# More slots for weight sums and key copies, and keys ahead of values in the first head group

### What is the reference?

```python
x = x + _layernorm(attn(_layernorm(x)))      # attn: scores = q k^T * SCALE * gamma**dist * causal
                                             #       out = (layernorm(scores v) * silu(x wg^T)) wo^T
x = x + _layernorm(ffn(_layernorm(x)))

def weight_quant(w):
    scale = 1.0 / jnp.clip(jnp.mean(jnp.abs(w)), EPS)
    wq = jnp.clip(jnp.round(w * scale), -1.0, 1.0) / scale
    return w + jax.lax.stop_gradient(wq - w)
```

### What was edited?

The sums get seven buffers in the prefix (three and four more in room that the own blocks use later) and eight in the own part (three and five more in the room of `xt`, `xnb` after the norms are over). `kp` gets six buffers in place of two. In prefix group 0 the value block of a tile comes four tiles after its key block, and the transposes of the next tile stand ahead of the key block. Slab 0 is loaded once the first tile has landed, slab 1 once slab 0 has landed, slabs 2 and 3 after a key block and a value block of group 0; before, all four were issued at the start. The two sets of buffers bring a few waits at the border between prefix and own part.

```diff
-    def b_pref(g, t):
-        return 2 * (g * NT + t)
+    LAG = 4
+    ORDER = []
+    for t0 in range(NT + LAG):
+        if t0 < NT:
+            ORDER.append(("k", 0, t0))
+        if t0 >= LAG:
+            ORDER.append(("v", 0, t0 - LAG))
+    for g0 in range(1, NG):
+        for t0 in range(NT):
+            ORDER += [("k", g0, t0), ("v", g0, t0)]
...
-        kp = [sbt("kp%d" % i, [128, 512], BF16) for i in range(2)]
+        kp = [sbt("kp%d" % i, [128, 512], BF16) for i in range(6)]
         vp = [sbt("vp%d" % i, [128, 512], BF16) for i in range(2)]
+        ms_pre = mst + [sbt("msp%d" % i, [128, 1024]) for i in range(4)]
+
+        cursor = xt_at
+        ms_own = mst + [sbt("mso%d" % i, [128, 1024]) for i in range(5)]
...
             def load_sum(i):
+                back = 7 if i < SUM_U0 else 8
                 if i == 0:
                     sync.wait_ge(const_rdy, 1)
-                if i >= 3:
-                    if (i - 3) % 2 == 0:
-                        sync.wait_ge(ms_dve, (i - 3) // 2 + 1)
+                if i == SUM_U0:
+                    sync.wait_ge(ms_dve, SUM_U0 // 2)
+                    sync.wait_ge(ms_act, SUM_U0 // 2)
+                if i == SUM_U0 + 3:
+                    sync.wait_ge(xn_rdy, 2 * NT)
+                    sync.wait_ge(tr_rdy, 4 * NT)
+                if i >= back and not SUM_U0 <= i < SUM_U0 + 8:
+                    if (i - back) % 2 == 0:
+                        sync.wait_ge(ms_dve, (i - back) // 2 + 1)
                     else:
-                        sync.wait_ge(ms_act, (i - 3) // 2 + 1)
-                sync.dma_start(out=mst[i % 3][:, :], in_=sum_src(i)).then_inc(ms_in[i % 3], 16)
+                        sync.wait_ge(ms_act, (i - back) // 2 + 1)
+                slot, landed, _ = sum_slot(i)
+                sync.dma_start(out=slot[:, :], in_=sum_src(i)).then_inc(landed, 16)
...
+            pool.wait_ge(x_in[0], 16)
             load_slab(0)
-            load_slab(1)
...
-            r = 2
+            pool.wait_ge(slab_in[0], 16)
+            load_slab(1)
+            pool.wait_ge(blk_done, b_k(0, 10))
+            load_slab(2)
+            pool.wait_ge(blk_done, b_v(0, 9))
+            load_slab(3)
+            r = 4
...
(VectorE)
-            for g in range(NG):
+            for t in range(NT + LAG):
+                if t + 2 < NT:
+                    ln_stats(t + 2)
+                if t + 1 < NT:
+                    ln_norm(t + 1)
+                if t >= LAG:
+                    v_prefix(0, t - LAG)
+            for g in range(1, NG):
...
(ScalarE, k_prefix)
-                if n >= 2:
-                    scalar.wait_ge(kv_used, n - 1)
-                scalar.copy(out=kp[n % 2][:, :], in_=bank[b % 3]).then_inc(act_ev, 1)
+                if n >= 6:
+                    scalar.wait_ge(kv_used, n - 5)
+                scalar.copy(out=kp[n % 6][:, :], in_=bank[b % 3]).then_inc(act_ev, 1)
...
(TensorE)
             ln_transpose(0)
-            for g in range(NG):
+            for t in range(NT + LAG):
+                if t + 1 < NT:
+                    ln_transpose(t + 1)
+                if t < NT:
+                    pe.wait_ge(tr_out, 2 * (t + 1))
+                    block_(b_k(0, t), t)
+                if t >= LAG:
+                    block_(b_v(0, t - LAG), t - LAG)
+                if t > LAG:
+                    state(0, t - LAG - 1)
+            for g in range(1, NG):
                 for t in range(NT):
-                    b = b_pref(g, t)
-                    if g == 0:
-                        pe.wait_ge(tr_out, 2 * (t + 1))
-                    block_(b, t)
-                    if g == 0 and t + 1 < NT:
-                        ln_transpose(t + 1)
-                    block_(b + 1, t)
+                    block_(b_k(g, t), t)
+                    block_(b_v(g, t), t)
```

More of the change, by code:

```diff
@@ L109, in build_program, with b_k, b_v @@
              + [("wg", g) for g in range(NG)] + [("wo", g) for g in range(NG)])
-    def b_pref(g, t):
-        return 2 * (g * NT + t)
+    LAG = 4
[8 more added lines that the diff above has]
+            ORDER += [("k", g0, t0), ("v", g0, t0)]
+    PLACE = {key: i for i, key in enumerate(ORDER)}
+    def b_k(g, t):
+        return PLACE["k", g, t]
+    def b_v(g, t):
+        return PLACE["v", g, t]
     B_OWN = 2 * NG * NT
@@ L125, in on_dve @@
         if b < B_OWN:
-            return b % 2 == 1
+            return ORDER[b][0] == "v"
         return b < B_G and (b - B_OWN) % 12 >= 8
@@ L135, in slab_of @@
         if b < B_OWN:
-            return 2 * (b // 2 // NT) + b % 2
+            return 2 * ORDER[b][1] + (ORDER[b][0] == "v")
         if b < B_G:
@@ L219, in build_program @@
         slab = [sbt("slab%d" % i, [128, FC * 512], BF16) for i in range(4)]
+        xt_at = cursor
         xt = [sbt("xt%d" % i, [128, D]) for i in range(2)]
@@ L238, in build_program @@
         att_end = cursor
-        cursor = qkv_at + 8192
-        kp = [sbt("kp%d" % i, [128, 512], BF16) for i in range(2)]
+        cursor = qkv_at
+        kp = [sbt("kp%d" % i, [128, 512], BF16) for i in range(6)]
         vp = [sbt("vp%d" % i, [128, 512], BF16) for i in range(2)]
+        ms_pre = mst + [sbt("msp%d" % i, [128, 1024]) for i in range(4)]
+        cursor = xt_at
+        ms_own = mst + [sbt("mso%d" % i, [128, 1024]) for i in range(5)]
         cursor = ms_at
@@ L367, in build_program @@
         y_st = [sem("y_st%d" % i) for i in range(3)]
-        ms_in = [sem("ms_in%d" % i) for i in range(3)]
+        ms_pin = [sem("ms_pin%d" % i) for i in range(7)]
+        ms_oin = [sem("ms_oin%d" % i) for i in range(8)]
         ms_dve = sem("ms_dve")
@@ L429, in build_program, with sum_slot @@
         out_st = [sem("out_st0"), sem("out_st1")]
+        def sum_slot(i):
+            if i < SUM_U0:
+                return ms_pre[i % 7], ms_pin[i % 7], i // 7 + 1
+            j = i - SUM_U0
+            return ms_own[j % 8], ms_oin[j % 8], j // 8 + 1
         def store_g(pool, i):
@@ L751, in v_prefix @@
             def v_prefix(g, t):
-                b, n = b_pref(g, t) + 1, g * NT + t
+                b, n = b_v(g, t), g * NT + t
                 vector.wait_ge(blk_done, b + 1)
@@ L766, in sums @@
                     if i % 2 == 0:
-                        vector.wait_ge(ms_in[i % 3], 16 * (i // 3 + 1))
-                        vector.tensor_reduce(out=a_(sum_col(i)), in_=mst[i % 3][:, :], axis=AX.X, op=ALU.add,
+                        slot, landed, count = sum_slot(i)
+                        vector.wait_ge(landed, 16 * count)
+                        vector.tensor_reduce(out=a_(sum_col(i)), in_=slot[:, :], axis=AX.X, op=ALU.add,
                                              apply_absolute_value=True).then_inc(ms_dve, 1)
@@ L775, in _ @@
             ln_norm(0)
-            for g in range(NG):
-                for t in range(NT):
-                    if g == 0:
[L779 to L782, removed]
+            for t in range(NT + LAG):
[6 more added lines that the diff above has]
+            for g in range(1, NG):
+                for t in range(NT):
                     if g == 2 and t == NT - 1:
@@ L802, in v_own @@
                         vector.wait_ge(kv_used, NG * NT)
+                        vector.wait_ge(ms_act, SUM_U0 // 2)
                     g = u // 4
@@ L1173, in k_prefix @@
             def k_prefix(g, t):
-                b, n = b_pref(g, t), g * NT + t
+                b, n = b_k(g, t), g * NT + t
                 scalar.wait_ge(blk_done, b + 1)
-                if n >= 2:
-                    scalar.wait_ge(kv_used, n - 1)
-                scalar.copy(out=kp[n % 2][:, :], in_=bank[b % 3]).then_inc(act_ev, 1)
+                if n >= 6:
+                    scalar.wait_ge(kv_used, n - 5)
+                scalar.copy(out=kp[n % 6][:, :], in_=bank[b % 3]).then_inc(act_ev, 1)
             def sums(pieces):
@@ L1182, in sums @@
                     if i % 2 == 1:
-                        scalar.wait_ge(ms_in[i % 3], 16 * (i // 3 + 1))
-                        scalar.activation(out=mst[i % 3][:, :], in_=mst[i % 3][:, :], func=AF.Abs,
+                        slot, landed, count = sum_slot(i)
+                        scalar.wait_ge(landed, 16 * count)
+                        scalar.activation(out=slot[:, :], in_=slot[:, :], func=AF.Abs,
                                           accum_out=a_(sum_col(i))).then_inc(ms_act, 1)
@@ L1194, in _ @@
             ln_out(0)
-            for g in range(NG):
+            for t in range(NT):
+                if t + 2 < NT:
+                    ln_root(t + 2)
+                if t + 1 < NT:
+                    ln_out(t + 1)
+                k_prefix(0, t)
+            for g in range(1, NG):
                 for t in range(NT):
-                    if g == 0 and t + 2 < NT:
-                        ln_root(t + 2)
                     if g == 2 and t == NT - 1:
@@ L1203, in _ @@
                     k_prefix(g, t)
-                    if g == 0 and t + 1 < NT:
```

(12 more changed lines are left out.)

### What did one profiled run look like?

How to read it: one execution, slowest core, us unless ns; L and a number is a source line. 1 busy time by engine, 2 the same in 40 slices (tenths; PEclk the granted TensorE clock), 3 DMA queues, 4 the chain that set the end, 5 groups by cost and what they waited for, 6 DMA issues and landing times.

```text
span 5240.7 us, 61092 instructions; the slowest of 8 cores (5195.0 to 5240.7 us)
## 1 busy us (share of the span) xinstructions
PE 4538.2 (87%) x22290; PEld 2103.5 (40%) x22290; DVE 2477.9 (47%) x2787; ACT 1393.9 (27%) x2129; POOL 395.4 (8%) x605
## 2 busy tenths in 40 slices
PE   4888898988979688398997988888999989999995
PEld 2444444444534344143342433333444434444442
DVE  3323433443431488355668358853345633438411
ACT  2222223333333244365653433001110001110000
POOL 0000000000011000022222322000000000000000
PEclk8999999999989899699998999999999999999997
DMA  6587347667578644599985887233222332222442
GB/s 140 142 220 205 115 134 182 175 181 186 173 191 233 194 167 177 184 327 325 328 274 167 255 212 215 69 67 117 77 73 91 83 117 73 74 76 73 98 129 85
DMA packets 180292, 838.67 MB, mean 160 GB/s; under 512 B 23072, under 2 KB 23072, under 8 KB 158752
## 3 DMA queue, kind: packets, MB, share of 16 engines
q1 hardware_dynamic: 122544, 572.58, 35.5%
q0 software_dynamic: 57456, 262.20, 18.5%
HBM read 784.34 MB, written 109.07 MB: 170 GB/s over the span
## 4 chain that ended last, share of the span: by engine, by line
PE 58%; DMA 25%; DVE 11%; issue 3%; ACT 2%; POOL 0%; DVEq 0%; POOLq 0%; SPq 0%; ACTq 0%
PE PA L1411 17%; PE PA L1614 11%; PE PA L1608 11%; DMA tgu_s<-ring 9%; PE PA L1639 8%; DMA mst<-wgu 4%; PE PB L1639 4%; DMA mst<-wd 2%; DVE ot L1007 2%; PE PT L1639 2%; PE PS L1639 2%; DMA out<-x2h 2%; DMA xt<-x_own 2%; DVE cols L734 1%; DMA xt<-x_pref 1%
## 5 line engine op out<-in xcount | busy, mean ns | idle before, releaser
L1608 PE MATMUL PA<-xq,ring 128*128 128x512 bf16 x4096 | 932.3, 381 | 82.0 <-DVE ring L1094 76.8
L1411 PE MATMUL PA<-slab,X 128*128 128x512 bf16 x4096 | 942.8, 390 | 41.9 <-ACT kp L1178 25.9
L1614 PE MATMUL PA<-xq,ring 128*128 128x512 bf16 x4096 | 947.1, 385 | 0.0
L1608 PEld LDWEIGHTS PA<-xq,ring 128*128 128x128 fp8e4 x4096 | 400.7, 98 | 574.6 <-issue 100.9
L1411 PEld LDWEIGHTS PA<-slab,X 128*128 128x128 bf16 x4096 | 404.1, 100 | 523.4 <-issue 93.4
L1614 PEld LDWEIGHTS PA<-xq,ring 128*128 128x128 fp8e4 x4096 | 405.9, 99 | 493.5 <-issue 30.9
L1639 PE MATMUL PA<-ring,reg 128*128 128x512 fp8e4 x2048 | 453.2, 384 | 27.5 <-DMA ring<-td_s 25.2
L1411 PE MATMUL PA<-X,slab 128*128 128x512 bf16 x2048 | 458.0, 381 | 0.0
L768 DVE TENSOR_REDUCE acols<-mst 128x1 f32<-128x1024 f32 x192 | 230.8, 1213 | 421.4 <-DMA mst<-wd 211.5
L1354 ACT ACTIVATE sg<-sg 128x512 f32<-128x512 f32 x256 | 160.7, 628 | 983.4 <-DVE sg L1120 983.2
L1120 DVE TENSOR_TENSOR sg<-PA,SBG 128x512 f32<-128x512 f32 x256 | 176.5, 690 | 395.3 <-PE PA L1608 395.1
(11 more groups left out here) (176 smaller groups left out, 3867.8 us busy)
## 6 DMA issues: line engine op xcount, KB each, us to landing
mst<-wgu SPq DMA_DIRECT2D x256, 512.0 KB, 5.5
stg<-wgu SPq DMA_DIRECT2D x64, 2048.0 KB, 23.0
ring<-tgu_s SPq DMA_DIRECT2D x192, 512.0 KB, 3.3
mst<-wd SPq DMA_DIRECT2D x128, 512.0 KB, 5.8
tds<-wd POOLq DMA_DIRECT2D x128, 512.0 KB, 6.5
ring<-td_s SPq DMA_DIRECT2D x128, 512.0 KB, 3.3
xt<-x_own SPq DMA_DIRECT2D x32, 1024.0 KB, 5.1
tgu_s<-ring POOLq DMA_DIRECT2D x64, 512.0 KB, 15.5
```

Of the source, the lines that this page charges most:

```text
L1411: m = pe.matmul(out=bank[b % 3], lhsT=lhsT, rhs=rhs, start=(k == 0), stop=(k == FC - 1), skip_group_check=True)
L1608: m = pe.matmul(out=psg, lhsT=wt[:, k * 128:(k + 1) * 128], rhs=xs[:, k * G:(k + 1) * G], start=(k == 0), stop=(k == FC - 1), skip_group_c ...
L1614: m = pe.matmul(out=psu, lhsT=wt[:, D + k * 128:D + (k + 1) * 128], rhs=xs[:, k * G:(k + 1) * G], start=(k == 0), stop=(k == FC - 1), skip ...
```

### What were the times without the change?

| what | value |
|---|---|
| median of 3 runs | 5261.6 us (5248.47, 5261.6, 5468.45) |
| the profiled execution | 5242.22 us |
| its span, slowest core | 5240.7 us |
| busy in the span | PE 87%, DVE 47%, ACT 27%, POOL 8% |
| chain that ended last | PE 58%, DMA 25%, DVE 11%, issue 3%, ACT 2% |
| of it DMA mst<-wgu and mst<-wd | 4% and 2% |
| PE busy, 216 to 350 us | 127.82 of 134 us |
| PE busy, 350 to 382 us | 17.76 of 32 us |
| PE busy, 788 to 1000, 1000 to 1211, 1211 to 1424 us | 189.04, 188.84, 189.65 us |
| PE busy, 1424 to 1636 us | 178.85 of 212 us |
| PE busy, 1636 to 1756 us | 105.07 of 120 us, DMA share 0.86 |

### Did it help?

New time over old: 0.9898, so faster.

The kernel became faster by 1.0%: the ratio of the times after to before is 0.9898, 95% interval 0.9877 to 0.9919. The medians are 5198 us against 5259 us, 60 us apart; by the ratio the gain is some 54 us (1.02% of 5259). The profiled execution of after has a span of 5206.2 us, that of before 5240.7 us. The latter is on the low side of its timed runs (5247.91 to 5268.59 us), the former on the high side of its own (most of them 5195 to 5208 us), so the two traces show only 35 of the 54 us.

The account below looks back on a forecast made before the run. TensorE was taken to set the attention part's time, stopping when DVE and ACT wait for weight pieces. Slots win 115 us, the first group loses 35: 80 less on 5262, about 5180; predicted 5175 us, range 5115 to 5235.

Parts of the forecast that it names:

- The prefix sums: Prefix groups 1 and 2: more slots win back half of the 50 us of waits for weight pieces, 25 us less.
- The own blocks: Own part: slots let sums run on during slab loads, winning 20 of about 23 us lost per group, 80 us.
- The gate blocks: Gate part: the DMA engines are nearly full there, so the slots win only 10 us.
- The first group: Prefix's first head group: loop 35 us and tail 17 us more, tiles starting about 17 us earlier; net 35 us more.
- The loop: First group, norm to norm: key block before the value block DVE waits for costs some 3.5 us a tile, 35 us.
- the tiles started earlier: Start of the first group: loading slab 0 alone lets the first tiles start about 17 us earlier.
- The tail of eight blocks: End of the first group: after the last norm eight blocks remain in place of three, 17 us more.
- The way to the other side: Slabs hold most DMA time; sums recover a third, about 40 us, first group loses 52 us: 5275 us, no faster.

### Why the kernel gained 1.0% and not more

The main cause of the measured gain is the number of buffers for the weight sums. With three of them and the rest of the change kept, the kernel took 5298.57 to 5312.75 us, ratio 1.0075 to the kernel before; with seven and eight, ratio 0.9898. The part that worked against it is the new order in the first head group: with the key block put back ahead of the transposes the ratio was 0.9811. The two together make most of the 1.0%: by the ratios the slots are worth 94 us (20 of them in output projection and feed-forward, which they do not touch), and all else together costs 40 us, as much as the first head group lost (39 us).

The prediction said 5175 us (5115 to 5235) from a sum of 115 us won by the slots and 35 us lost in the first group, with 0.62 on a change within 2%. The time, about 5200 us, lies in the range, on the side forecast; the gain of 54 us is about two thirds of the 80 us of the sum, and one of its terms was mis-sized most.

- **The prefix sums, 25 us, as half of two waits of together 50 us.** Prefix groups 1 to 3 fell by 22 us (431.3 to 408.9). The size is right, in part by luck: the 19.08 and 30.57 us were flights of loads, and TensorE's own idle time in those two places was 6.2 and 14.2 us (134 - 127.82, 32 - 17.76). With three slots and the rest of the change kept these groups took 424.7 us, so the slots gave 16 us and the rest of the change 7.
- **The own blocks, 20 us of 23 at each of four head groups, 80 us.** This is the term that was mis-sized most. The own part fell by 47 us (835.7 to 789.1), 12 us a group. The reading of the wait was right: when the slabs of the own and gate parts were cut to half their bytes and all else was left alone, the own part took 736.5 us without a gap on TensorE. What was taken too lightly is how far the pieces are starved, and for how long. While three slabs were in flight, 49 us, they held 76.6% of the DMA engines' time and the pieces 19.5%, 51 GB/s where 160 are needed; in the kernel before, with three slots, it was 20.8%, 57 GB/s. Slots do not change this division, they only store pieces ahead. By these figures (an estimate) the pieces fall 5.3 MB short in 49 us, ten of 0.524 MB, and eight slots hold at most eight: ten us of TensorE's time were idle between 846 and 884 us. With five slots the own part took 807.5 us.
- **The gate blocks, 10 us.** They fell by 9 us (247.5 to 238.5), and with three slots they took 247.9 us. Right.
- **The first group, 35 us worse.** It became 39 us worse, from 229.2 to 268.4 us, and the mechanism was the one stated: the key block stood in the loop norm, transposes, value block, eviction. With the key block ahead of the transposes most turns of the loop took 10.3 us again and the group ended at 219.7 us. That 39 is so near 35 is luck, as two terms were off in opposite directions. The loop was to cost 35 us over ten tiles; by the medians of the cores it cost 49 us (15.7 us a tile against 10.8; before, a turn took 10.3 us on three cores, and 11.2 us at a granted clock of 0.81 on four). Of the 5.8 us between one turn at 16.1 us and one at 10.3 us the key block itself is 3.45 us; 1.66 us more are matmuls and 0.81 us transposes at the lower clock (32 matmuls in 8.73 us where 7.07 is usual, 16 transposes in 1.86 us where 1.05 is), to which the clock fell while TensorE idled 5.5 to 5.7 us in a turn. The granted clock was 0.82 from 84 to 234 us, a mix of the two levels of 1.2 and 2.4 GHz. Against this the tiles started earlier than the 17 us predicted: the sixth norm came 26 us earlier (79.0 against 105.3 us, medians), 20 of them by the one by one loading and 6 because no value block waits for the second slab. The tail of eight blocks in place of three cost 16.5 us (32.4 against 15.9), 17 predicted.
- **The way to the other side,** that slabs take most of the DMA engines however many pieces are waiting and the sums recover only a third, was true as to the share, which stayed at a fifth (20.8% and 19.5%). The slots recovered 74 us all the same (with three of them and the rest kept, prefix, own and gate blocks took 16, 49 and 9 us longer), two thirds of the 115 us expected, since a store helps even where the share is fixed.

That the clock falls with idle time is told in the Trainium skill, "TensorE: Matmul & The Clock Gate", section "What's actually happening": the array runs at half or at full rate by how busy it has lately been. The trace agrees: the same 16 transposes took 1.86 us after 5.72 us of idle time and 1.05 us after 2.09 us.

The lag of four tiles by itself neither won nor lost: without it, and with the key block in its old place, the ratio was 0.9791, and group 0 ended at 218.0 us against 219.7 us with it. The lag trades 15 us of value blocks at the end for 5 us less of waiting for the second slab at the start and 8 us less where the last two slabs are loaded, which the lag keeps apart (the longest wait for an x tile there was 5.47 us with it and 15.83 us without).

Still open: why slots six to eight gave less each than slots four and five, and why output projection and feed-forward took some 20 us longer in the runs with three and five slots (3507 and 3510 us against 3486 before and 3488 after). It is not the number of slots: with eight slots and half slabs it took 3505 us too (cores 0 to 3), and in the one profile of after it ranges from 3473 to 3512 us by core.

### What carries over to other kernels?

Before adding buffers against a burst, compute the rate that the starved stream gets during the burst and how long the burst lasts: the buffers must hold the difference, and they don't change how the DMA engines are divided. Take both from the stretch in which the burst is in flight: here four us behind it, in which the starved stream had the engines alone, would have raised its rate from 51 to some 72 GB/s. A wait shown in the chain is the flight of one load; the idle time of the busy engine in that stretch is what can be won. When a loop runs across two in-order engines, look at what stands on the loop's path in each program: a block moved between a transpose and the block that the other engine waits for costs its full time at every turn, and more if the idle time lowers the clock.

### What did the runs show of the hardware?

SyncE's queue of 0.5 MB pieces got 20.8% of the DMA engines' time beside a queue of slab loads when three pieces could wait, and 19.5% when eight could: the depth of the queue did not raise its share. Where both queues had work the packets went one for one (221 and 219), so the queue with the larger packets got the larger share. Two pauses of different length had different prices: after 2.09 us of idle time TensorE's 16 transposes took 1.05 us, after 5.72 us they took 1.86 us, and 32 matmuls behind them 8.73 us where 7.07 us is usual, as in the timeline of after at full clock:

```profile
244.31 7.07 PE L1463 MATMUL PA<-slab,X 128*128 128x512 bf16 x32
```
